# A routed FFN – recurrence – FFN block on one core: scatter order of the last tiles, the engine that normalises the second pair, the PSUM banks of the last pair

### What does this kernel compute?

```python
x = x + 0.5 * ffn(layernorm(x))      # x: 16 x 512 tokens, 128 wide
x = x + attn(layernorm(x))
x = x + 0.5 * ffn(layernorm(x))

def ffn(x):                          # 8 experts, 128 -> 512 -> 128
    h = mod(int(x[:, 0] + x[:, 1]), 8);  sel = (h, mod(h + 1, 8))
    for e in experts:  acc += any(sel == e) / 2 * (relu(x @ W1[e] + b1[e]) @ W2[e] + b2[e])

def attn(x):
    t   = (x @ W_U * W_V).sum(-1) + x @ W_toP
    lam = sigmoid(sigmoid(x @ W_F) @ W_lam);  u = t @ B_mat
    s   = lam * s + u                # a recurrence along the 512 steps of each sequence
    return (t + s @ C_mat) @ W_fromP
```

### What was edited?

There are three edits. In GpSimd's scatter loop, steps 0 to 31 stay as they were. In step 32 (no gather is left from there on) tile 29 is scattered once `h_ready[0]` of tile 32 has come, and then tile 30 at `h_ready[1]`; from then on every step scatters tile j - 2, so the loop is one step shorter. Both passes use the loop. Second, the eight rows of pair 1 are normalised by GpSimd at the head of `middle`, after `ln2_ready[0]`, with a semaphore of their own (`mxn_pool`); ScalarE's `norm(1, 0)` and `norm(1, 1)` are gone, and `xpose(1)` waits for GpSimd. Third, the outputs of the last pair (q = 7) go to banks 0 and 1, which `xpose` no longer needs; `out_x(7)` waits for the last `evac` in place of `add_out(6)`.

```diff
+        def out_bank(q):
+            return 5 if q < NPAIR - 1 else 0
...
             def middle():
+                pool.wait_ge(ln2_ready[0], 1)
+                for u in range(XC):
+                    ins = g.tensor_scalar(XN[1][:, u, :], X[:, XC + u, 0:D], X[:, XC + u, D + 1:D + 2], X[:, XC + u, D:D + 1],
+                                          ALU.mult, ALU.add)
+                ins.then_inc(mxn_pool, 1)
...
-                for j in range(NJ + BEHIND):
+                for j in range(NJ + BEHIND - 1):
                     tile = Tile(r, j)
                     if j + AHEAD < NJ:
...
                         gather(tile + AHEAD)
-                    if j >= BEHIND:
+                    elif j == NJ - AHEAD:
                         pool.wait_ge(o_ready, (tile + -BEHIND).done())
+                        pool.wait_ge(h_ready[0], tile.done())
+                        scatter(tile + -BEHIND)
+                    back = BEHIND if j < NJ - AHEAD else BEHIND - 1
+                    if j >= back:
+                        pool.wait_ge(o_ready, (tile + -back).done())
                         if tile.valid():
                             pool.wait_ge(h_ready[1], tile.done())
-                        scatter(tile + -BEHIND)
+                        scatter(tile + -back)
...
             norm(0, 1)
-            norm(1, 0)
             evac(0)
-            norm(1, 1)
...
-                pe.wait_ge(mxn, 2 * q + 1)
+                if q == 1:
+                    pe.wait_ge(mxn_pool, 1)
+                else:
+                    pe.wait_ge(mxn, 2 * q - 1 if q else 1)
...
-                    if q >= 1:
+                    if q == NPAIR - 1:
+                        pe.wait_ge(mev, NPAIR)
+                    elif q >= 1:
                         pe.wait_ge(mx2, 2 * q - 1 + h)
                     for u in range(4):
-                        nc.tensor.matmul(ps[:, 5 + h, u * P:(u + 1) * P], XT[q % NXT][:, h, u * P:(u + 1) * P], m1[:],
+                        nc.tensor.matmul(ps[:, out_bank(q) + h, u * P:(u + 1) * P], XT[q % NXT][:, h, u * P:(u + 1) * P], m1[:],
```

### Where does the old version spend its time?

The page is one execution under the profiler, slowest core; times in us unless marked ns, Lnnn a source line. Parts: engine busy times, 40 slices in busy tenths (PEclk is TensorE's granted clock), DMA queues, the critical chain, the costliest instruction groups (busy, mean ns, idle before and its releaser), DMA issues.

```text
span 609.0 us, 15987 instructions
## 1 busy us (share of the span) xinstructions
PE 521.4 (86%) x5291; PEld 440.3 (72%) x5291; DVE 431.0 (71%) x1013; ACT 295.6 (49%) x494; POOL 321.4 (53%) x409
## 2 busy tenths in 40 slices
PE   0259899999999999956799836999999999999990
PEld 0126489999999999942466614579999999999980
DVE  6895777777777777746876689457777777777761
ACT  2353655555555565512888300065565555555540
POOL 2031747777777767350016610255777677777543
PEclk9998999999999999997999967799999999999996
DMA  9997111112111112109003380011111111112100
GB/s 245 325 223 104 36 37 50 45 47 50 51 48 45 50 44 52 32 30 261 17 1 71 71 140 1 15 41 43 51 47 49 45 48 46 48 50 50 36 28 17
DMA packets 45530, 40.96 MB, mean 67 GB/s; under 512 B 5813, under 2 KB 38923, under 8 KB 45458
## 3 DMA queue, kind: packets, MB, share of 16 engines
q1 hardware_dynamic: 35378, 21.65, 16.1%
q0 software_dynamic: 9088, 17.87, 11.0%
q10 hardware_dynamic: 992, 0.44, 0.4%
HBM read 23.00 MB, written 17.83 MB: 67 GB/s over the span
## 4 chain that ended last, share of the span: by engine, by line
PE 71%; DVE 13%; issue 5%; DMA 3%; ACT 3%; POOL 2%; SPq 2%; POOLq 0%; DVEq 0%; ACTq 0%
PE ps L765 19%; PE ps L747 10%; PE ps L749 10%; PE ps L748 10%; PE ps L767 10%; PE ps L727 3%; PE ps L677 3%; PE ps L783 2%; SPq L363 2%; DVE X L1111 1%; DMA X<-in_L_attn_x 1%; DVE bn L1090 1%; POOL G L479 1%; PE ps L829 1%; DMA X<-x1d 1%
## 5 line engine op out<-in xcount | busy, mean ns | idle before, releaser
L1038 DVE SCALAR_TENSOR_TENSOR hlo<-ps,hhi 128x1024 f16<-128x1024 f32 x144 | 174.1, 1210 | 102.8 <-ACT hhi L586 102.8
L586 ACT ACTIVATE hhi<-ps 128x1024 f16<-128x1024 f32 x144 | 145.5, 1011 | 170.6 <-PE ps L749 170.6
L765 PE MATMUL ps<-w2s,hhi 128*128 x1136 | 202.3, 273 | 0.0
L479 POOL DMA_INDIRECT G<-rows,places x142 | 142.0, 1000 | 100.5 <-DVE places L994 44.6
L767 PE MATMUL ps<-w2s,hlo 128*128 x1136 | 194.9, 219 | 0.0
L747 PE MATMUL ps<-xhi,w1s 128*128 128x256 f16 (+1 forms) x736 | 168.1, 248 | 3.9 <-DVE xlo L1032 2.1
L749 PE MATMUL ps<-xhi,w1s 128*128 128x256 f16 (+1 forms) x736 | 168.0, 248 | 0.0
L748 PE MATMUL ps<-xlo,w1s 128*128 128x256 f16 (+1 forms) x736 | 168.0, 248 | 0.0
L765 PEld LDWEIGHTS ps<-w2s,hhi 128*128 128x128 f16 x1136 | 111.0, 98 | 12.1
L767 PEld LDWEIGHTS ps<-w2s,hlo 128*128 128x128 f16 x1136 | 111.1, 98 | 1.3
L487 POOL DMA_INDIRECT x1d<-O,places x71 | 71.2, 1003 | 41.6 <-issue 29.1
(11 more groups left out here) (235 smaller groups left out, 510.1 us busy)
## 6 DMA issues: line engine op xcount, KB each, us to landing
rows<-X SPq DMA_DIRECT2D x2, 2080.0 KB, 21.3
rows<-X SPq DMA_DIRECT2D x4, 1040.0 KB, 7.5
X<-in_L_attn_x SPq DMA_DIRECT2D x8, 512.0 KB, 7.2
X<-x1d SPq DMA_DIRECT2D x8, 512.0 KB, 7.2
G<-rows,places POOLq DMA_INDIRECT x142, 2.6
w1r<-in_L_ffn_W SPq DMA_DIRECT2D x1, 2048.0 KB, 10.8
x1d<-O,places POOLq DMA_INDIRECT x71, 2.3
out<-O,places POOLq DMA_INDIRECT x71, 2.3
```

The lines of the kernel that those rows point to most:

```text
L479: nc.gpsimd.indirect_dma_start(out=G[tile.slot][:, s, :], out_offset=None, in_=rows, in_offset=bass.IndirectOffsetOnAxis(ap=places[:, tile ...
L586: nc.scalar.activation(hhi[tile.k][e][:, :, 0:tile.cols], H[e][:, :, 0:tile.cols], ACT.Relu).then_inc(hi_done[e], 1)
L765: nc.tensor.matmul(Y[tile.k][:, s, :], hhi[tile.k][e][:, c, tok], w, start=first, stop=False, skip_group_check=True)
L1038: v.scalar_tensor_tensor(out=hlo[tile.k][e][:, :, c], in0=H[e][:, :, c], scalar=0.0, in1=hhi[tile.k][e][:, :, c], op0=ALU.max, op1=ALU.sub ...
```

### How long did it take before?

| | us |
|---|---|
| median of three runs | 610.79 (609.43 to 611.56) |
| the profiled execution | 610.69 |
| its span, first to last instruction | 609.0 |
| PE busy | 521.4 (86%) |
| VectorE busy | 431.0 (71%) |
| ScalarE busy | 295.6 (49%) |
| GpSimd busy | 321.4 (53%) |

### What was expected?

PE is full in both FFN passes, so gains lie only in the passes' tails (GpSimd's scatter backlog) and the middle. 2.6 + 0 + 1.5 = 4.1 us off 610.69 gives 606.6; range 605.0 to 608.9.

### Faster or slower?

Run time went down by 0.82%.

The changed kernel took 604.66 us (median of five runs, 604.21 to 606.74) beside 610.79 us of the kernel before; the ratio is 0.9918 with a 95% interval of 0.9902 to 0.9934. Two further measurements on other occasions gave 606.82 (0.9939, 0.9921 to 0.9956) and 606.05 (0.9928, 0.9908 to 0.9947). Over all of them the changed kernel's 17 runs have a mean of 606.0, the kernel before's 62 runs one of 610.2: **4.2 us less**.

A forecast was written before the change was run, and what follows sets the result against it.

The forecast's parts named there:

- Edit 1: Tails of both passes: GpSimd's scatter backlog goes, tile 34's scatter waits for its collect; 2.6 us, bounds 2.0 and 3.8.
- GpSimd's start after the wait: Tails of both passes: time from a release to the scatter's start, the unknown, taken as 0.86 us.
- the gather's 0.28: Start of the second pass: alternative wake-up of 0.28 us, which would make the gain 1.9 us in each pass.
- the edit only moves a backlog: Rival, tails of both passes: the scatter edit pays nothing, 1.5 us remain, 609.2; chance 0.08.
- Edit 2: Start of the middle: moving pair 1's eight rows from ScalarE to GpSimd gains 0, bounds 0 and 0.1 us, costs 0.
- the six unused matmuls hold PE: Start of the middle: they hold PE until 289.19, so evac(0) moving up 0.1 to 0.3 us gains nothing.
- the nearest row's 0.45: Middle: a two-input 128x128 GpSimd operation of 0.45 us; each normalised row was taken as 0.45 to 0.5.
- The slack of 0.87 us a row: Before xpose(1): GpSimd's eight rows cost nothing until the eighth ends at 292.4, up to 0.87 us each.
- The Trainium skill's rule on instructions of VectorE with two inputs from SBUF: Middle: they and GpSimd's SBUF reads hold each other up; by 289.4 only one-input statistics run beside, so no cost.
- Edit 3: End of the middle: out_x(7) starts behind out_s(6), VectorE's wait before its last outputs goes; 1.5 us, bounds 1.3 and 1.6.
- The clock as a rival: Rival, 30 unused matmuls behind the second sort: at the lower clock they lose 3.9 us, leaving 610.5; chance 0.10.
- GpSimd's slow rows: Rival, at xpose(1): rows of 1.38 us eat the 4.1 us gain; 1.7 us a row gives 613.2; chance 0.04.

The follow-up runs named there:

- one_behind: Changed kernel with tile 33 scattered in step 34 and tiles 34 and 35 one tile behind; 606.84 us, ratio 0.994.
- no_cover: Changed kernel without the six unused matmuls behind the first transposes; 605.40 us, ratio 0.9918.
- rows_tripled: Changed kernel with 16 more normalisations of the same size by GpSimd, output unused, ahead of its eight; 609.90 us, ratio 1.0.
- banks_only: Kernel before with only the last pair's outputs moved to banks 0 and 1; 608.10 us, ratio 0.9962.
- scatters_only: Kernel before with only the scatter loop changed, two tiles behind from step 32; 608.81 us, ratio 0.997; again 607.88, 0.9964.

### Why was the prediction right, and where it was off?

The three terms of the sum held in size: their sum was 4.1 us, the trace has 4.46, and the means of all runs differ by 4.2.

- **Edit 1** (2.6 us forecast, 2.75 in the trace). The step held in both tails. GpSimd's start after the wait was the unknown: 0.79 us (592.96 - 592.17) where the sum took 0.86 from the release by PE; the gather's 0.28 was the wrong neighbour. That the queue still sets the end, and that the edit only moves a backlog, is refuted by the wait of 1.50 us and by `one_behind`.
- **Edit 2** (0 forecast, bounds 0 and 0.1; 0.13 in the trace). The size was right but for 0.03 us; one step was not. By the prediction the six unused matmuls hold PE, so that an earlier `evac(0)` brings nothing. But in the kernel before the products' weight load waited for `evac(0)` and came at 289.14, 0.05 us behind its end (288.09 + 1.00). Edit 2 moved `evac(0)` up by 0.16 us against the transposes (1.29 us behind their start before, 1.13 now), and the products followed by 0.11. There the gain ends: without the unused matmuls (`no_cover`) the products come only another 0.03 us sooner. What covers ScalarE's rows is its own waiting for PE, ahead of `evac(0)` (1.35 us now) and ahead of the first sigmoid (2.07 us now). Of the 0.13, 0.05 was lost again ahead of it: VectorE's five rows of pair 0 took 1.42 us beside GpSimd's, 1.37 before. A row on GpSimd took 0.46 us, the nearest row's 0.45. The slack of 0.87 us a row is confirmed by `rows_tripled`. The Trainium skill's rule on instructions of VectorE with two inputs from SBUF ("SBUF — State Buffer", Who interferes with whom) found nothing to act on by 288.2, as forecast. In `rows_tripled` such instructions, of 0.15 to 0.28 us, did stand beside GpSimd's rows: the longest of its 24 rows took 0.53 us, no more than in the changed kernel, and some of VectorE's took 0.22 to 0.28 us where they had taken 0.16 to 0.19, which agrees with it.
- **Edit 3** (1.5 us forecast, 1.58 in the trace, but 2.1 to 2.3 in the runs of `banks_only`). The path was right, and the trace's 1.58 lies within the bounds, 1.3 to 1.6. The runs' 2.3 us have an interval of 1.2 to 3.4 and don't show that more was gained. They leave room for it, and a way in which it could come about was seen: where the clock falls in PE's gaps, as in both profiled executions of the first edit alone, the old banks cost 1.53 us more, and the edit closes these gaps. The prediction has no term for that, as its sizes come from an execution in which the clock stayed up there. Whether this put the first median below the range, or chance did, the runs don't tell: the mean of the same five runs and the two later medians lie inside.
- **The clock as a rival** was looked for at the wrong place. The 30 unused matmuls took 8.34 us where they had taken 8.30, in the other kernels of 30 between 8.03 and 8.34: no loss of 3.9 us. The clock acted elsewhere: behind short gaps of PE, those of the old banks among them, and in the second sort, which took 26.6 us in five of the fourteen profiled executions and 27.8 in the others, the kernel before's and the changed kernel's first among these.
- **GpSimd's slow rows**, the slower rival, fell with 0.46 us a row, far from the 1.38 at which it would have eaten the gain.

### What carries over to other kernels?

When a queue in a profile shows nothing but "issue" ahead of instructions whose inputs have long been there, the earlier work that could have gone out in its idle time is worth just the backlog; here moving it further brought nothing. Work taken off an engine that another one covers turns into idle time; look for what ends last before counting it, and on PE look at the weight loads too, for here they showed the wait that the matmuls' rows did not. And an edit that closes a short gap on PE may bring more than the gap, where the clock can fall behind it.

### What did the runs show of the hardware that was not expected?

Two gaps of 1.11 us (`no_cover`) and gaps of 1.49 and 0.34 us (`scatters_only`) on PE were followed by a fall of the granted clock from 1.00 to 0.50 for some 3.5 us in some executions and not in others: the kernel before has the latter gaps and kept its clock. The places where the clock falls after the first pass lie between 270.1 and 273.3 us in the profiled executions of this study, 1.7 to 3.8 us behind the last `collect`, and so at no fixed distance from the kernel's own events. By the Trainium skill ("TensorE: Matmul & The Clock Gate", Part 1) the measure behind the clock runs on its own and doesn't start anew with a kernel; these positions agree with it. The falls behind gaps (1.5 us each) and the second sort's length, 26.6 or 27.8 us from its first matmul to the unused ones, with the clock rising early or late there, are steps of 1.2 to 1.5 us, large enough for the spread of the runs; that they are its only cause is not shown.

A GpSimd `tensor_scalar` of 128x128 with two factors from SBUF took 0.46 us, VectorE's own in the same kernel 1.42 us for five. The five took 1.37 us in each profiled execution without edit 2, where GpSimd does nothing beside them, and 1.42 or 1.43 in each with it.
